# Self attention: which place of a step the tasks of the shared bank take, and a copy between two exponentials

### What does this kernel compute?

```python
nx = _rmsnorm(X, g1)
Q = (nx @ Wq.T).reshape(B, S, H, dk).transpose(0, 2, 1, 3)
Kc = nx @ Wkc.T
Vc = nx @ Wvc.T
scores = jnp.einsum('bhsd,btd->bhst', Q, Kc) * scale
attn = jax.nn.softmax(scores, axis=-1)
out = jnp.einsum('bhst,btd->bhsd', attn, Vc)
out = out.transpose(0, 2, 1, 3).reshape(B, S, d) @ Wo.T
X = X + out
nx = _rmsnorm(X, g2)
logits = xf @ Wr.T + expert_bias
```

### What does the change do?

Six tasks move: X0 from 1A to 0C, W0 from 2A to 1C, Q0 from 3B to 3C, Q1 from 5B to 5C, Y0 from 6A to 6B, Y1 from 6B to 7A; L moves from 7B to 7C. V, X1, W1 and K stay. On ScalarE `copy_o` goes between the two exponentials of its step instead of behind the tasks.

```diff
-    TASKS = {(0, "B"): ["V"], (1, "A"): ["X0"], (1, "B"): ["X1"], (2, "A"): ["W0"], (2, "B"): ["W1"],
-             (3, "B"): ["Q0"], (4, "C"): ["K"], (5, "B"): ["Q1"], (6, "A"): ["Y0"],
-             (6, "B"): ["Y1"], (7, "B"): ["L"]}
+    TASKS = {(0, "B"): ["V"], (0, "C"): ["X0"], (1, "B"): ["X1"], (1, "C"): ["W0"], (2, "B"): ["W1"],
+             (3, "C"): ["Q0"], (4, "C"): ["K"], (5, "C"): ["Q1"], (6, "B"): ["Y0"],
+             (7, "A"): ["Y1"], (7, "C"): ["L"]}
...
-        def exponentials(b, u):
+        def exponentials(b, u, between=None):
             g, v = unit(b, u, 2), (u + 2) % UNITS
             for a in range(2):
+                if a == 1 and between:
+                    copy_o(*between)
                 act.wait_ge(max_done, 2 * g + a + 1)
...
+                between = (b - 1, 1) if u == 0 and lo < 0 else (b, 0) if u == 4 and lo <= 0 <= hi else None
                 if live(u, 2, lo, hi):
-                    exponentials(b, u)
+                    exponentials(b, u, between)
+                elif between:
+                    copy_o(*between)
...
-                if u == 0 and lo < 0:
-                    copy_o(b - 1, 1)
-                if u == 4 and lo <= 0 <= hi:
-                    copy_o(b, 0)
```

### Where does the old version spend its time?

How to read it: one execution, slowest core, us unless ns; L and a number is a source line. 1 busy time by engine, 2 the same in 40 slices (tenths; PEclk the granted TensorE clock), 3 DMA queues, 4 the chain that set the end, 5 groups by cost and what they waited for, 6 DMA issues and landing times. The chain is left out here.

```text
span 1359.6 us, 23742 instructions
## 1 busy us (share of the span) xinstructions
PE 1157.4 (85%) x6564; PEld 725.7 (53%) x6565; DVE 905.0 (67%) x1999; ACT 672.6 (49%) x1465; POOL 312.8 (23%) x563
## 2 busy tenths in 40 slices
PE   4899999999999999898988998899637838999970
PEld 2444545454544545444555565556426627888860
DVE  4777777777777777645666676667367635666655
ACT  2166566665656565565455565555223414444430
POOL 1001001010101010153033312300017872444440
PEclk9599999999999999998999999999768978999995
DMA  4313232323222232411122322112398852333329
GB/s 106 82 26 73 62 87 63 86 63 78 65 62 74 62 81 62 98 63 32 52 73 79 109 93 78 62 63 79 125 293 285 267 187 87 102 97 101 100 77 364
DMA packets 111333, 139.32 MB, mean 102 GB/s; under 512 B 14512, under 2 KB 91952, under 8 KB 111280
## 3 DMA queue, kind: packets, MB, share of 16 engines
q1 hardware_dynamic: 102448, 116.43, 31.0%
q0 software_dynamic: 6528, 17.90, 3.4%
q10 hardware_dynamic: 2304, 4.33, 0.8%
HBM read 69.74 MB, written 45.30 MB: 85 GB/s over the span
## 5 line engine op out<-in xcount | busy, mean ns | idle before, releaser
L480 DVE TENSOR_REDUCE xa_row_max<-at_ps_s 128x1 f32<-128x512 f32 x512 | 329.6, 686 | 142.5 <-PE at_ps_s L596 141.5
L376 ACT ACTIVATE xa_probs<-at_ps_t 128x512 f32<-128x512 f32 x512 | 285.3, 597 | 184.5 <-PE at_ps_t L607 183.4
L596 PE MATMUL at_ps_s<-xa_k_slab,xa_q_slab 96*128 96x512 f32 x512 | 248.9, 492 | 15.9 <-DVE xa_row_max L480 6.6
L607 PE MATMUL at_ps_t<-xa_q_slab,xa_k_slab 100*128 100x512 f32 x512 | 211.5, 417 | 0.4 <-ACT xa_probs L376 0.4
L596 PEld LDWEIGHTS at_ps_s<-xa_k_slab,xa_q_slab 96*128 96x128 f32 x512 | 100.5, 197 | 180.6 <-DVE xa_row_max L480 150.5
L619 PE MATMUL at_ps_o<-xa_probs,xa_v_aug 128*32 128x512 f32 x1024 | 138.1, 612 | 1.0 <-ACT xa_probs L376 0.9
L297 POOL TENSOR_TENSOR xa_tick<-xa_tick 128x1 f32<-128x1 f32 x40 | 7.7, 192 | 453.9 <-PE at_ps_o L619 373.7
L607 PEld LDWEIGHTS at_ps_t<-xa_q_slab,xa_k_slab 100*128 100x128 f32 x512 | 97.8, 192 | 24.6 <-ACT xa_probs L376 11.8
L903 POOL TENSOR_TENSOR sa_tick<-sa_tick 128x1 f32<-128x1 f32 x80 | 16.3, 209 | 295.8 <-DVE sa_mv L1033 175.9
L1170 PEld LDWEIGHTS at_ps_t<-xa_ident,sa_probs 128*128 128x128 f32 x512 | 56.6, 143 | 48.1 <-issue 39.3
L1690 ACT ACTIVATE mo_s_act<-mo_ps_h 128x256 f32<-128x256 f32 x72 | 27.7, 384 | 106.9 <-PE mo_ps_h L1968 106.9
(11 more groups left out here) (211 smaller groups left out, 2368.2 us busy)
## 6 DMA issues: line engine op xcount, KB each, us to landing
mo_x_rows<-rows_x_scratch SPq DMA_DIRECT2D x72, 129.0 KB, 2.1
xa_k_slab<-xa_k_hi SPq DMA_DIRECT2D x128, 64.0 KB, 2.4
xa_q_slab<-xa_q_hi SPq DMA_DIRECT2D x64, 128.0 KB, 2.4
mo_x_rows<-x_tok_scratch SPq DMA_DIRECT2D x16, 512.0 KB, 6.8
mo_stage<-in_w13T SPq DMA_DIRECT2D x9, 512.0 KB, 6.3
xa_xt<-in_x SPq DMA_DIRECT2D x8, 512.0 KB, 3.4
xa_k_slab<-xa_k_lo SPq DMA_DIRECT2D x64, 64.0 KB, 2.3
xa_q_slab<-xa_q_lo SPq DMA_DIRECT2D x32, 128.0 KB, 2.3
```

The costliest lines, as they stand in the source:

```text
L376: act.activation(probs[:, i % 8, :], ps_t[:, i % T_BANKS, :], ACT.Exp, scale=DK ** -0.5).then_inc(exp_done, 1)
L480: dve.tensor_reduce(row_max[:, par, t, c:c + 1], ps_s[:, i % S_BANKS, :], AX.X, ALU.max).then_inc(max_done, 1)
L596: pe.matmul(ps_s[:, i % S_BANKS, :], q_slab[0:96, 2 * p + c // 2, t * P:(t + 1) * P], k_slab[0:96, HP * p + c, :], start=True, stop=True). ...
L607: pe.matmul(ps_t[:, i % T_BANKS, :], k_slab[0:100, HP * p + h, c * P:(c + 1) * P], q_slab[0:100, 2 * p + h // 2, :], start=True, stop=True ...
```

### What were the times without the change?

| what | value |
|---|---|
| profiled execution, its span | 1361.43 us, 1359.6 us |
| PE, DVE, ACT busy in the span | 85%, 67%, 49% |
| first and last start of the scores of self attention (L1201) | 613.6 and 951.2 us |
| turning (L1170), 64 units | 70.6 us |
| weighing the values (L1184), 64 units | 70.0 us |
| normalizing (L1063), 128 x 493 ns | 57.8 us |
| `copy_o` (L989), median of 16 | 588 ns |

### Faster or slower?

Faster: a run takes 1.3% less time than it did.

The changed kernel took 1346.61 us, the median of four runs (1346.07 to 1349.75), against 1365.82 us (1363.42 to 1367.3) for the kernel before. The recorded ratio of the runs is 0.9872, with a 95% interval from 0.9848 to 0.9896; the quotient of the two medians is 0.9859, inside it. The kernel became faster, by 19 us in the medians. The two profiled executions took 1361.43 us (span 1359.6) and 1346.90 us (span 1345.1), so 14.5 us of the gain can be followed in the traces.

A forecast was written before the change was run, and what follows sets the result against it. TensorE was taken to set the pace in self attention. Gains of 1.0 us at the output bank and 0.4 at Y1, about 1.4 in each of five to six bodies, some 8 us, gave 1357.5 us, range 1350 to 1366.

The forecast's parts named there:

- weighing of step 5, now that the output copy comes between the exponentials: Self attention, TensorE's wait for the output bank: the copy comes well before the weighing, so its 1.0 us goes.
- X1, now a turning and a weighing behind X0: Self attention, TensorE's wait before X1: a whole turning and weighing now separate it from X0, so it loses 0.7 us.
- Y1, less a new wait of L for Y1's copy: Self attention: Y1 loses 0.7 us, but L waits for Y1's copy behind step 7's exponentials; counted as 0.4 us.
- Q0, now behind the scores: Self attention, TensorE's wait before Q0: the scores put about 1 us of work in its 1.7 us wait.
- W1, because W0 now lies ahead of the turning: Step 2: W1 waits for VectorE's addition, starting 3.6 us after the turning; its wait grows by about 1.3 us.
- X0, for V's later copy: Self attention: X0 waits some 0.2 us for V's copy, which `copy_o` delays.
- The step that failed: Final sum: about 1.4 us in each of the five to six full bodies, some 8 us in all.
- the first and last bodies give little: Self attention: beyond the five to six full bodies, the first and last were said to add little to some 8 us.
- The term that stood against it: W1 in self attention: its wait grows by about 1.3 us, since turning and weighing leave about 2 us before it.
- The feared other side: W1's addition slips behind VectorE's chain, Q0's wait stays; bodies lose 0.5 to 1 us, about 1370 us; slower had 0.12.

### Why was the prediction right in its direction and wrong in its size?

**Main cause.** The kernel became faster because TensorE, which sets the pace of self attention, waits less for two banks of PSUM, the memory that its results go to: the one that the eleven small tasks of the table share and the one of the attention outputs. Both parts of the change are needed, and their gains nearly add up. A body, the eight steps in which one batch entry is worked on, took 43.10 us before. With the output copy alone moved between the exponentials it took 42.03 us, and the kernel 1356.02 us against 1361.65 for the kernel before beside it (ratio 0.9915 to 0.9970). With the table of tasks alone a body took 41.95 us, and the kernel 1354.7 us (0.9912 to 0.9982). With both, a body took 41.0 us, and the kernel 1346.61 us against 1365.82 (0.9848 to 0.9896).

**Direction: right.** The forecast was 1357.5 us, range 1350 to 1366, a gain of 7.9 us; the time was 1346.6 us, below the range. The gain was 14.5 us between the two traces and 19.2 us between the medians, about twice what was forecast or somewhat more.

**The terms of a body, one by one** (the body from 761.78 us before, that from 754.34 us after; waits as start of the next block less the block's length where nothing waits; turning, weighing and scores are the three blocks of every step). Of the tasks, V and X turn the values and the next entry's input, K and Q project it, W is the output product of the entry before, and Y and L prepare the router's input and multiply it; each waits until the one before it has been read out of the shared bank.

| term | forecast, us | measured, us |
|---|---|---|
| weighing of step 5, now that the output copy comes between the exponentials | -1.0 | -1.07 |
| X1, now a turning and a weighing behind X0 | -0.7 | -0.79 |
| Y1, less a new wait of L for Y1's copy | -0.4 | -0.78 |
| Q0, now behind the scores | -1 | -0.87 |
| W1, because W0 now lies ahead of the turning | +1.3 | +1.32 |
| X0, for V's later copy | +0.2 | +0.49 |
| the rest: blocks that wait for nothing | none | -0.35 |
| sum | -1.4 as stated (the terms give -1.6) | -2.05 |

**Where the sum failed.** The step that failed is the last one, 1.4 us in each of five to six bodies.

First, the count of bodies. It was read from a stretch of 240 us in which each wait showed five times. V, the task that turns the values, starts eight times, so seven lengths of a body shrink, from 303.44 to 286.57 us in all, 16.9 us. Seven times 1.4 us would have been 9.8.

Second, the size of a body's gain: not 1.4 us but 2.05 to 2.09 in the bodies of full clock in which X0 waits 0.4 to 0.5 us (bodies 3 to 6, counted by V's starts from 0), and 2.4 to 2.6 us where X0 waits about 0.1 us or less (1 to 3, and 6 to 7). Of the 0.65 us missing in the table, 0.38 is the wait of L, which did not come: Y1's copy had ended at 791.22 us and L started at 791.56, straight behind the scores. Another 0.35 is the rest that was put at nothing, 0.2 is the sum of the terms as stated, and X0's longer wait took 0.29 back.

Third, "the first and last bodies give little". The first length gave 3.1 us, of which roughly 1.2 us is the granted clock, 0.96 before and 1.00 after. That is an estimate: with Q1 alone put back the first length was 43.24 us at 0.96, about 0.15 of it Q1's own, against 41.85 in the changed kernel. The last length gave 2.6 us.

Against these, V's first start came 0.6 us later and the work after its last start took 0.9 us longer, so the last L of self attention started 15.3 us earlier (963.54 against 978.88). The stage behind it gave 0.8 us of that back.

**The missing term.** The rest of 0.35 us a body is no wait. Read block by block, it lies at the three tasks that went from ahead of the scores to behind them. Q0 took 1.91 us to the next block before (779.00 to 780.91) and 1.82 after (772.82 to 774.64), Q1 1.91 and 1.82, L 1.88 (799.89 to 801.77) and 1.80 (791.56 to 793.36). The turning behind Q0 and Q1 takes 0.96 to 0.97 us instead of 1.02 behind the scores. The moves of X0 and W0, which stood behind a turning and now stand ahead of one, changed these lengths by no more than 0.04 us, and Y0 and Y1 exchange places. The products have three shapes: full ones (`128*128`) in the turning and the tasks, `128*64` in the weighing and pairs of `64*128` in the scores. A task ahead of the scores adds a change of shape, and a task behind them flows into the turning without one. Q0 and Q1 so give about 0.15 us each and L 0.09, the move of W0 takes 0.04, which is the rest to 0.01 us. The weighing takes the same 1.02 to 1.03 us to the scores as to a full product.

One run shows this by itself: with Q1 alone put back ahead of the scores, where it waits for nothing either, a body grew by 0.15 us, and Q1 took 1.92 instead of 1.82 us to the next block. For Q0 and L it is read from the traces and not tested. The Trainium skill ("TensorEngine Tiling (Array Packing)", Key Properties) says "Mode switching requires drain" and gives no figure; this trace is in line with it, with that 0.10 us. It does not show the drain itself. The first weights of the turning behind Q1 are loaded 0.43 us ahead of its first product (783.95 against 784.38) and those of the scores behind Q1 only with it (783.20), so weights that come late would explain the time as well, and no run tells the two apart.

**The term that stood against it was right, partly by luck.** W1 waits for VectorE's addition, which stands in order behind the copy and the normalizing of the step. The forecast had W1 start 3.6 us after the turning, and it started 3.4 us after it; it took the wait before as 0.27 us, that of the weights, where the product itself waited 0.1. The two errors cancel in the +1.3. The mechanism is shown: with W0 alone put back behind the turning of step 2, W1's wait fell from 1.34 to 0.50 us, Q0's from 0.82 to 0.62, and the body by 1.1 us, and the kernel took 1340.36 us against 1361.65 for the kernel before (ratio 0.9780 to 0.9867). W0's move therefore cost time inside a change that gained it. The feared other side, in which Q0's wait would not shrink and each body would lose 0.5 to 1 us, did not come: Q0's wait halved, from 1.77 to 0.90 us.

**What stays open.** The medians differ by 19.2 us, the traces by 14.5, and the interval of the ratio (14 to 21 us) holds both. The difference lies almost wholly on the side of the kernel before: its profiled execution took 1361.43 us, less than any of its four timed runs and 4.4 us less than their median, while that of the kernel after is 0.3 us from its median. Why that execution was shorter is not shown; stretches at the lower clock are a candidate, which was not tried. The sixteen runs of the kernel before beside the experiments fit it at their ends: the longest (1368.94 us) had the lowest mean clock, 0.935, and the shortest (1356.74 us) 0.944.

### What carries over to other kernels?

Where an in-order engine sets the pace and many small tasks share one buffer, list what reads each task's result and in which place that reader stands in its own queue; then put at least one full block of other work between neighbours, and more before a task whose reader stands late. A wait removed on the engine that sets the pace was worth its full length in each pass here (1.07 us of wait, 1.07 us of body), so count the passes in the whole trace and not in the window that was read. Judge each move of a table by itself: here one of them, W0's, cost 1.1 us a body while the rest of the change gained about 3.

### What did the runs show of the hardware that was not expected?

TensorE's granted clock fell for some microseconds while the engine was at work. In the kernel with the output copy alone, busy time of the engines in short stretches (columns: stretch, length, busy us of PE, PEld, DVE, ACT, POOL with counts, granted clock, DMA share, GB/s):

```profile
838.00:840.00 2.00, 2.00 (x20) 1.86 (x16) 1.97 (x5) 0.71 (x3) 0.00 (x0) 1.00 0.04 16
840.00:841.00 1.00, 1.00 (x5) 0.30 (x4) 0.25 (x1) 0.19 (x1) 0.00 (x0) 1.00 0.00 0
841.00:842.00 1.00, 1.00 (x7) 0.94 (x6) 0.83 (x2) 0.00 (x0) 0.00 (x0) 0.65 0.74 268
842.00:843.00 1.00, 1.00 (x7) 0.67 (x7) 0.56 (x2) 0.96 (x2) 0.00 (x0) 0.50 1.04 261
843.00:844.00 1.00, 1.00 (x12) 1.00 (x12) 0.96 (x3) 0.31 (x2) 0.00 (x0) 0.50 0.84 166
844.00:845.00 1.00, 1.00 (x11) 0.67 (x8) 0.57 (x2) 0.19 (x1) 0.00 (x0) 0.64 1.16 326
845.00:846.00 1.00, 1.00 (x8) 0.42 (x6) 0.00 (x0) 1.00 (x4) 0.00 (x0) 1.00 0.89 302
```

The share goes from 1.00 to 0.50, that is from 2.4 to 1.2 GHz, and back, though TensorE is busy in the whole of the three microseconds before; its last wait, 0.7 us before Y1, had ended at 834.4 us. The body that holds it took 43.62 us against 42.03 for its neighbours, 1.6 us more. That is more than the copy's whole gain in a body, so bodies are compared only at equal clock. The Trainium skill ("TensorE: Matmul & The Clock Gate", What's actually happening) says that activity releases the throttle; here the throttle came back during activity, and no run shows what set it off.
